# A decoder layer on one core: another order in cross-attention, later waits for constants, unread products at four stage edges, and a spread of the experts' combinations and scatters

### What does this kernel compute?

```python
x = x + _L0_attn_ref(_layernorm(x), w_q, w_k, w_v, w_o)          # softmax(q k^T / 8, causal) v, times w_o
x = x + _L0_xattn_ref(_layernorm(x), ctx, ctx, Wq, Wk, Wv)       # relu projections, softmax(q k^T / 4) v
# the last block:
nx = _rmsnorm(X, g1)
Q = (nx @ Wq.T).reshape(B, S, H, dk).transpose(0, 2, 1, 3)
Kc, Vc = nx @ Wkc.T, nx @ Wvc.T
X = X + (softmax(Q Kc^T / 8) Vc).reshape(B, S, d) @ Wo.T
xf = _rmsnorm(X, g2).reshape(-1, d)
rw = jax.nn.softmax(xf @ Wr.T + expert_bias, axis=-1)
topw, topi = jax.lax.top_k(rw, 2)
topw = jax.nn.softmax(topw, axis=-1)
shared = _swiglu(xf, sW1, sW2, sW3)
h = jax.nn.silu(jnp.einsum('td,efd->etf', xf, eW1)) * jnp.einsum('td,efd->etf', xf, eW3)
eo = jnp.einsum('etf,edf->etd', h, eW2)
return X + shared + jnp.einsum('te,etd->td', combine, eo)        # combine holds topw at topi
```

### What does the change do?

Five things are done. The two tables of cross-attention's places get other numbers, so that the same steps are put out in another order. In the third stage TensorE's wait for the constants moves from its start to the first scores, and VectorE's from its start to the first routing. Matrix products whose result nobody reads are put on TensorE at the start of self-attention, at the end of cross-attention, ahead of and behind the last products of the third stage's shared expert, and ahead of the experts' last products. In the experts four combinations instead of six are made with each of the last eight pairs, so that 32 instead of 48 are made in passing and the rest after the last pair; the eight scatters of the last sequence, two with each of the first four pairs before, go two each to pairs 0 and 1 and one each to pairs 4, 7, 10 and 13; and the first rows are transposed ahead of the loads of the first experts' numbers into registers.

```diff
@@ -82,6 +82,11 @@
             o = (kc * TT + t) * P
             m = eng.transpose(bank[:, :].bitcast(F16)[:, o:o + P], x16[:, t, kc * P:(kc + 1) * P], k.id16[:, :])
     return m
+
+
+def stay_busy(eng, bank, l, r, count):
+    for _ in range(count):
+        eng.matmul(bank, l, r, start=True, stop=True)
 
 
 def turned_view(bank):
@@ -587,6 +592,7 @@
                     project_next(2 * half + n)
 
         eng.wait_ge(k.ready, k.total)
+        stay_busy(eng, pp[1][:, 0:P], k.id16[:, :], k.id16[:, :], 76)
         side_by_side(over(weighted_values), over(scores), over(scores_for_max), over(projections, NU + 3), next_stage(),
                      project_last(range(NG - 1), END + SELF_LAST[0]), project_last(range(NG - 1, NG), END + SELF_LAST[1]))
 
@@ -952,55 +958,55 @@
 CROSS_TURN = 13.0
 CROSS_PLACE = {
-    ("PE", "S"): (0.314, 0.314, 1.544, 2.525, 2.525, 8.141, 8.141, 8.497, 8.497, 9.966, 9.966, 11.032, 11.343, 11.451, 12.805,
...
-    ("PE", "CT"): (-21.103, -21.103),
...
-    ("ACT", "V"): (18.596, 18.596),
...
+    ("PE", "S"): (-0.577, -0.577, 0.147, 1.896, 1.896, 5.668, 5.668, 7.478, 7.478, 8.681, 8.681, 9.81, 10.851, 10.851, 11.508,
...
+    ("PE", "CT"): (-23.762, -23.762),
...
+    ("ACT", "V"): (17.498, 18.218),
...
-    ("POOL", "CX"): (34.289,),
...
-    ("SP", "CX"): (2.323,),
...
+    ("POOL", "CX"): (19.241,),
...
+    ("SP", "CX"): (-13.688,),
...
 CROSS_BEGIN = {
-    ("PE", "CT"): (-16.511, -16.171),
...
-    ("ACT", "V"): (25.069, 25.069),
...
-    ("POOL", "CX"): (33.191,),
-    ("SP", "CX"): (-12.11,),
...
+    ("PE", "CT"): (-22.978, -22.978),
...
+    ("ACT", "V"): (23.793, 23.793),
...
+    ("POOL", "CX"): (-41.87,),
+    ("SP", "CX"): (-44.809,),
...
@@ -1310,6 +1316,8 @@
         eng.wait_ge(s_one, 64)
         eng.wait_ge(s_vones, 1)
         side_by_side(over(all_scores), over(values), over(shared_banks, NU + 1))
+        eng.wait_ge(s_e, SU * NU)
+        stay_busy(eng, pS[0][:, :], QT[1][0:KR, 0, 0:P], KT[1][0:KR, 0, :], 8)
 
     def cast_high(eng, b, h):
 
@@ -2176,6 +2184,8 @@
         def scores(b, i):
             pair, kc, par = i // TT, i % TT, b % 2
             if i == 0:
+                if b == 0:
+                    eng.wait_ge(s_pre, NPRE)
                 eng.wait_ge(s_nd, 32 * (b + 1))
             ks = slice(kc * P, (kc + 1) * P)
             for n in range(4):
@@ -2245,6 +2255,10 @@
                     m = eng.matmul(out[:, :], l, r, start=(n == 0), stop=(n == 5))
                     n += 1
             m.then_inc(signal, 1)
+
+        def idle_scores(count):
+            eng.wait_ge(s_e, 16 * B)
+            stay_busy(eng, pS[0][:, :], K[0][0:D, 0, 0:P], Q[0][0:D, 0, 0, :], count)
 
         def back(b):
             for h in range(2):
@@ -2271,6 +2285,8 @@
                 up_half(pb[1 - c], c, C, s_h3)
             for h in range(2):
                 yield at("PE", "O", b, h)
+                if b == B - 1 and h == 0:
+                    idle_scores(10)
                 eng.wait_ge(s_hh, 2 * b + h + 1)
                 eng.wait_ge(s_hhi, 2 * b + 2)
                 eng.wait_ge(s_hlo, 2 * b + 2)
@@ -2298,9 +2314,9 @@
                                skip_group_check=True)
             m.then_inc(s_rk, 1)
 
-        eng.wait_ge(s_pre, NPRE)
         eng.wait_ge(weights.split_done, ATT)
         side_by_side(over(back), over(route), over(sums), over(values), over(all_scores), over(front))
+        idle_scores(8)
 
     def scalar_program(eng):
         def norm(b):
@@ -2471,6 +2487,9 @@
             eng.tensor_copy(IF[:, :, :], I8[:, :, 0:2]).then_inc(s_r, 1)
             eng.wait_ge(s_r, NR * b + 6)
 
+            if b == 0:
+                eng.wait_ge(s_pre, NPRE)
+                eng.wait_ge(s_at, 8)
             after(eng, s_sent[b % 2], 128 * (b // 2))
             eng.tensor_scalar(N2[:, b % 2, :, 2 * C], back_at[:, :], float(2 * T * b), None, ALU.add).then_inc(s_mk, 1)
             eng.tensor_copy(N2[:, b % 2, :, 2 * C + 2], IF[:, :, 0]).then_inc(s_mk, 1)
@@ -2560,8 +2579,6 @@
         eng.memset(ones32[:, :], 1.0).then_inc(s_pre, 1)
         eng.memset(ones16[:, :], 1.0).then_inc(s_pre, 1)
         eng.memset(MR[:, :, :, :].rearrange("p a b t -> p (a b t)").bitcast(F32), 0.0).then_inc(s_pre, 1)
-        eng.wait_ge(s_pre, NPRE)
-        eng.wait_ge(s_at, 8)
         eng.wait_ge(head.s_bias, 16)
         side_by_side(over(back), over(route), over(sums), over(front), over(norm, 1), splits())
 
@@ -2746,7 +2763,8 @@
     returns = [(b, h * HT + t, n) for b in range(B) for h in range(2) for n in range(2) for t in range(HT)]
     R0 = groups[0].count * TT * 2
     FIRST_BACK = firsts[1] + XB + 2
-    PER = 6
+    PER = 4
+    IN_PASSING = 8 * PER // (2 * TT)
 
     TABLED = 3
     TAILS = Tables.STEPS // TABLED + XB + 2
@@ -2755,8 +2773,8 @@
 
         if p < firsts[1] + 2:
             return range(0)
-        lo = (p - firsts[1] - 2) * PER
-        return range(min(lo, R0), min(lo + PER, R0))
+        lo, most = (p - firsts[1] - 2) * PER, IN_PASSING * 2 * TT
+        return range(min(lo, most), min(lo + PER, most))
 
     def tensor_program(eng):
         expert = {}
@@ -2816,15 +2834,17 @@
                         i += 1
             m.then_inc(s_o, 1)
 
+        turn_rows(0)
         for h in range(2):
             expert_of(0, h)
-        turn_rows(0)
         for p in range(NP):
             hidden(p)
             if p >= 1:
                 turn_hidden(p - 1)
             if p >= 2:
                 make(p - 2)
+        eng.wait_ge(s_hh, NP - 1)
+        stay_busy(eng, pH[NP % 2][:, 0, :], xt[:, 0, 0, 0, 0, :], w13[0][:, 0, 0, :], 5)
         make(NP - 2)
         turn_hidden(NP - 1)
         make(NP - 1)
@@ -2917,7 +2937,7 @@
             if p >= 2:
                 for i in returns_at(p - 2):
                     combine(i)
-        for i in (*returns_at(NP), *range(R0, len(returns))):
+        for i in range(IN_PASSING * 2 * TT, len(returns)):
             combine(i)
 
     def gpsimd_program(eng):
@@ -2933,20 +2953,21 @@
                 eng.indirect_dma_start(out=back[:, :], out_offset=bass.IndirectOffsetOnAxis(ap=back_to[:, p % IB, h:h + 1], axis=0),
                                        in_=eo[:, p % EB, h, :], in_offset=None).then_inc(s_st[p % EB], 16)
 
-        def scatter(t):
+        def scatter(t, n):
 
             b = B - 1
-            for n in range(2):
-                eng.indirect_dma_start(out=groups[1].sent[:, :],
-                                       out_offset=bass.IndirectOffsetOnAxis(ap=sent_at[:, b % 2, n, t:t + 1], axis=0),
-                                       in_=N2[:, b % 2, t, :],
-                                       in_offset=None).then_inc(s_sent[b % 2], 16)
-
+            eng.indirect_dma_start(out=groups[1].sent[:, :],
+                                   out_offset=bass.IndirectOffsetOnAxis(ap=sent_at[:, b % 2, n, t:t + 1], axis=0),
+                                   in_=N2[:, b % 2, t, :],
+                                   in_offset=None).then_inc(s_sent[b % 2], 16)
+
+        last_rows = [(t, n) for t in range(TT) for n in range(2)]
+        scatters = {0: last_rows[0:2], 1: last_rows[2:4], 4: last_rows[4:5], 7: last_rows[5:6], 10: last_rows[6:7], 13: last_rows[7:8]}
         for p in range(NP + 2):
             if p < NP:
                 low(p)
-            if p < TT:
-                scatter(p)
+            for t, n in scatters.get(p, ()):
+                scatter(t, n)
             if p >= 2:
                 send_back(p - 2)
```

More of the change, by code:

```diff
@@ L954 @@
 CROSS_PLACE = {
-    ("PE", "S"): (0.314, 0.314, 1.544, 2.525, 2.525, 8.141, 8.141, 8.497, 8.497, 9.966, 9.966, 11.032, 11.343, 11.451, 12.805,
-                 12.805),
-    ("PE", "AV"): (8.298, 9.565, 9.992, 9.992, 12.778, 13.006, 14.166, 14.883),
-    ("PE", "TO"): (24.088, 24.088),
-    ("PE", "CT"): (-21.103, -21.103),
-    ("PE", "QK"): (-15.922, -15.922, -8.071, -3.644, -1.912, -1.912, 5.584, 5.769),
-    ("PE", "XT"): (-3.644, -3.644),
-    ("PE", "V"): (11.088, 18.117, 18.117, 22.429),
@@ L963 @@
[L963 to L969, removed]
-    ("ACT", "V"): (18.596, 18.596),
-    ("DVE", "MX"): (-22.691, -14.267, -14.267, -14.267, -9.691, -9.691, -9.691, -9.691, -9.691, -9.691, -9.691, -9.691, -9.691,
-                 -9.691, -9.691, -9.691),
@@ L973 @@
-    ("DVE", "OT"): (28.051,),
-    ("DVE", "XW"): (-26, -25.9),
[L975 to L979, removed]
-    ("POOL", "CX"): (34.289,),
-    ("SP", "NP"): (-13.195,),
-    ("SP", "CX"): (2.323,),
-    ("SP", "KQ"): (2.796, 22.634),
-    ("SP", "LD"): (16.763, 22.634, 22.811, 22.811),
+    ("PE", "S"): (-0.577, -0.577, 0.147, 1.896, 1.896, 5.668, 5.668, 7.478, 7.478, 8.681, 8.681, 9.81, 10.851, 10.851, 11.508,
+                 11.508),
@@ new lines @@
+    ("PE", "AV"): (6.556, 8.627, 8.627, 9.543, 11.093, 12.133, 13.014, 14.322),
+    ("PE", "TO"): (23.611, 23.611),
+    ("PE", "CT"): (-23.762, -23.762),
+    ("PE", "QK"): (-16.271, -16.271, -9.252, -5.433, -2.389, 3.562, 3.562, 5.8),
```

(49 more changed lines are left out.)

### What did one profiled run look like?

How to read it: one execution, slowest core, us unless ns; L and a number is a source line. 1 busy time by engine, 2 the same in 40 slices (tenths; PEclk the granted TensorE clock), 3 DMA queues, 4 the chain that set the end, 5 groups by cost and what they waited for, 6 DMA issues and landing times. The chain is left out here.

```text
span 1944.9 us, 46493 instructions
## 1 busy us (share of the span) xinstructions
PE 1752.6 (90%) x16808; PEld 990.7 (51%) x16808; DVE 1400.0 (72%) x3433; ACT 1174.9 (60%) x2285; POOL 1097.9 (56%) x1102
## 2 busy tenths in 40 slices
PE   5999999999999999979999999878899999779994
PEld 2666767667767677733333333222343344346663
DVE  5867666666776667466887787756799888657677
ACT  2756656666666666537887787763666666435552
POOL 2766666666666666635433443023667776646664
PEclk9999999999999999979999999897999999889998
DMA  6432323223332333413333322201001100224465
GB/s 199 106 67 67 67 57 67 65 60 72 75 71 63 70 75 69 68 51 55 66 67 66 66 57 35 42 12 33 23 28 56 60 32 26 88 68 133 118 212 196
DMA packets 102545, 141.36 MB, mean 73 GB/s; under 512 B 16400, under 2 KB 66352, under 8 KB 102320
## 3 DMA queue, kind: packets, MB, share of 16 engines
q1 hardware_dynamic: 95408, 119.44, 25.9%
q0 software_dynamic: 6912, 18.95, 2.8%
HBM read 53.77 MB, written 33.90 MB: 45 GB/s over the span
## 5 line engine op out<-in xcount | busy, mean ns | idle before, releaser
L821 POOL TENSOR_TENSOR a_P_lo<-a_PR,a_P_hi 128x384 f16<-128x384 f32 (+1 forms) x384 | 379.4, 1003 | 268.1 <-ACT a_PR L630 124.7
L1469 DVE TENSOR_REDUCE x_NM<-x_pm 128x1 f32<-128x512 f32 x512 | 322.5, 684 | 91.2 <-PE x_pm L1208 88.7
L739 DVE CUSTOM_DVE_ANT_0 a_pm<-a_pm,a_causal 128x128 f32<-128x128 f32 (+3 forms) x512 | 243.3, 511 | 131.4 <-PE a_pm L511 126.6
L1389 ACT ACTIVATE x_PR<-x_pS 128x512 f32<-128x512 f32 x512 | 281.6, 598 | 79.8 <-PE x_pS L1224 74.6
L630 ACT ACTIVATE a_PR<-a_pS 128x384 f32<-128x384 f32 (+1 forms) x384 | 202.1, 526 | 146.4 <-PE a_pS L535 143.8
L633 ACT ACTIVATE a_P_hi<-a_pS 128x384 f16<-128x384 f32 (+1 forms) x384 | 203.0, 529 | 26.7 <-PE a_pa L554 26.6
L1236 PE MATMUL x_pa<-x_PR,x_V 128*32 128x256 f32 x2048 | 163.1, 403 | 0.4 <-ACT x_PR L1389 0.4
L511 PE MATMUL a_pm<-a_KA,a_QA 128*128 128x128 f16 (+3 forms) x512 | 124.5, 303 | 38.6 <-issue 20.2
L533 PE MATMUL a_pS<-a_QA,a_KA 128*128 128x512 f16 (+3 forms) x512 | 152.8, 302 | 1.9 <-ACT a_P_hi L633 1.3
L534 PE MATMUL a_pS<-a_QB,a_KB 128*128 128x512 f16 (+3 forms) x512 | 148.6, 303 | 0.0
L552 PE MATMUL a_pa<-a_V_hi,a_P_hi 128*128 128x65 f16 x1280 | 135.8, 194 | 0.9 <-POOL a_P_lo L821 0.8
(11 more groups left out here) (410 smaller groups left out, 5007.3 us busy)
## 6 DMA issues: line engine op xcount, KB each, us to landing
a_QA<-a_nat_q_hi SPq DMA_DIRECT2D x128, 128.0 KB, 2.3
first_keys<-sent SPq DMA_DIRECT2D x80, 129.0 KB
a_KA<-a_nat_k_hi SPq DMA_DIRECT2D x64, 128.0 KB, 2.3
a_KA<-a_nat_k_lo SPq DMA_DIRECT2D x64, 128.0 KB, 2.4
a_QB<-a_nat_q_lo SPq DMA_DIRECT2D x64, 128.0 KB, 2.4
a_KB<-a_nat_k_hi SPq DMA_DIRECT2D x64, 128.0 KB, 2.3
e_ga<-back SPq DMA_DIRECT2D x16, 512.0 KB
first_keys<-in_w SPq DMA_DIRECT2D x12, 512.0 KB
```

What stands on the lines that cost most here:

```text
L739: eng.tensor_tensor_reduce(out=pm[i % 2][:, 0:n], in0=pm[i % 2][:, 0:n], in1=causal[:, T - n:T], scale=1.0, scalar=NEG, op0=ALU.add, op1=A ...
L821: eng.tensor_tensor(P16[1][:, m % RH, 0:n], PR[:, m % RF, 0:n], P16[0][:, m % RH, 0:n], ALU.subtract).then_inc(s_el, 1)
L1389: eng.activation(PR[:, kc, j, :], pS[i % 2][:, :], ACT.Exp, scale=SCALE).then_inc(s_e, 1)
L1469: eng.tensor_reduce(NM[:, v % 2, c:c + 1], ring_bank("max", v, n)[:, :], AX.X, ALU.max, negate=True).then_inc(s_red, 1)
```

### How fast was the old version?

| | before |
|---|---|
| median of 3 runs | 1943.97 us (1941.51 to 1946.72) |
| profiled execution: its own time | 1946.62 us |
| profiled execution: span | 1944.9 us |
| granted TensorE clock, mean | 0.96 |
| TensorE busy | 1752.6 us (90%) |
| VectorE busy | 1400.0 us (72%) |
| ScalarE busy | 1174.9 us (60%) |
| GpSimd busy | 1097.9 us (56%) |

### What was expected?

The prediction took TensorE as nearly full in cross-attention and VectorE as the limit in the experts' last eight pairs. Its terms, 3.5 + 1 + 2.5 + 4.5 + 0.5 = 12 us, gave 1932 us, range 1922 to 1941.

### Did it help?

The edit saved 1.8% of the run time.

| | before | after |
|---|---|---|
| median | 1943.53 us (1941.51 to 1946.72, 4 runs) | 1907.86 us (1905.66 to 1910.60, 4 runs) |
| ratio, 95% interval | 1 | 0.9818 (0.9801 to 0.9835) |
| profiled execution: its own time | 1946.62 us | 1905.66 us |
| profiled execution: span | 1944.9 us | 1903.9 us |
| granted TensorE clock, mean | 0.96 | 0.968 |

First the lines that answer to those shown of before.

The account below looks back on a forecast made before the run.

Parts of the forecast that it names:

- cross-attention's new order: Cross-attention's steps put out in another order: counted as 0 us, since TensorE is busy 46.84 of 50 us there.
- 6 us either way: Margin set around the 0 us for cross-attention's new order, as a worse order loses as easily.
- The rival that was named: Cross-attention's new order costs half a microsecond in each of 32 units, 16 us, ending at 1948 us; slower got 0.06.
- The edge to the third stage: Cross-attention to last stage: TensorE's 6.0 us wait for GpSimd's constants moves later, perhaps 3.5 us go; the rest is barrier.
- The clock at the edges: Unread products raise the clock: 1 us at the third stage's start, at most 1 us at the edge to the experts.
- the edge to the experts: First transposes stood 3.9 us behind register loads: transposing first hides about 2 us, warmer clock at most 1; 2.5 us counted.
- The experts: Last eight pairs, VectorE the limit: four combinations instead of six save 0.82 us a pair, 5.7 over seven; 4.5 net.
- the spread scatters: Scatters spread over the experts' pairs: put at 0.5 us together with the unread products at the start.
- What the tail gives back: After the last pair: the queue must store the sixteen postponed combinations' rows before fetching the last two batches, 1.2 us lost.
- What was priced from rows: All terms except cross-attention's new order: 3.5 + 1 + 2.5 + 4.5 + 0.5 = 12 us.

### Why was the prediction wrong?

**The main cause.** The change is faster mainly by one row of the tables that order cross-attention, the places of SyncE's loads. Put alone into the kernel before, this row took the time from 1938.5 to 1914.8 us (ratio 0.9871, 0.9842 to 0.9900) and cross-attention from 467.3 to 443.7 us; with it alone taken out of the changed kernel, 1931.7 us were left (0.9956 of before). Before, six loads of 128 KB for the next sequence stood in SyncE's queue ahead of the 4 KB row of maxima that the third unit of the running sequence needs; the new row lets the maxima go out behind three of them. In the trace of before TensorE waited for these maxima six times, 13.2 us in all, and with the one row changed not once.

**The clock added to the price.** Behind four of the six waits (2.06 to 3.63 us long) the granted clock was 0.83, 0.67, 0.83 and 0.57 over ten microseconds in which TensorE was busy 9.7 us or more; behind the two shorter ones (1.45 and 1.26 us) it stayed at 1.00. Ten microseconds at a mean clock c hold 10 x (1 - c) us less of TensorE's work: 1.7 + 3.3 + 1.7 + 4.3 = 11.0 us, an estimate that takes all of the work there to follow TensorE's clock. The starts of the units show less: beside the kernel with the one row changed, before falls behind by 21.9 us at and behind the six waits, 13.2 for the waits and 8.7 for what followed them. Another 2.1 us were lost at the third unit of the stage, where the wait was for loads of queries and not for the maxima. With the one row changed the stage was 23.6 us shorter; with the whole change it was 23.1 us shorter, and 4.4 us of waits for the maxima stayed.

**The step that failed: cross-attention's new order "can't be priced" and was counted as 0.** The prediction took TensorE's busy share of one stretch (46.84 of 50 us at clock 0.98) as a sign that the whole stage had little to give, and its 6 us either way come from no row. Of the 3.16 idle us of that very stretch 2.26 were one of the waits for the maxima. The list of waits of before had 13.3 us for them in two rows, and the change moves the row of places that governs them, one that the diff as printed leaves out: in SyncE's loads a place of 22.811 becomes 30.574, past the place of the third unit's maxima, which lies at 25.8 before and 23.95 after. Read together, these offer up to 13 us for the new order without the clock. The rival that was named, an order that costs half a microsecond in each unit, had the sign wrong. Behind the step stood the notion that an order is one thing: four engines' new places together were worth nothing (ratio 1.0001, 0.9977 to 1.0024, with SyncE's places left as before), and one queue's row 23.7 of the 27.9 us that both tables bring.

**The edge to the third stage: right.** 3.5 us were forecast for moving the wait for constants, which was 6.0 us long. Without any unread products it is 2.1 us, so 3.9 us went; with them it is 0.4 us, as the unread products stand in the rest. The stretch from the last unit of cross-attention to the third stage's first result went from 54.4 to 50.9 us in before and after, and from 55.8 to 51 us between other kernels with the old and the new edge, 3.5 to 5 us.

**The clock at the edges: nothing at two, more than counted at one.** A microsecond was counted for a warmer clock at the third stage's start. The clock there is 0.50 as before, and without any unread products the edge takes 51.0 against 50.9 us. At the start of self-attention the 76 unread products ran until 10.35 us and the clock was full at the next transposes, but TensorE was busy only 0.70 of the following 4.60 us, and its first projections ran at 0.53 of the clock again; the full pace (0.38 us a product instead of 0.63) was reached at 19.3 us with the 76 and at 18.9 us without. After, the windows of these two stretches:

```profile
11.00:15.60 4.60, 0.70 (x10) 0.45 (x8) 4.02 (x4) 0.87 (x2) 4.39 (x4) 1.00 1.10 349
15.60:19.00 3.40, 3.36 (x9) 1.32 (x10) 0.12 (x1) 0.60 (x1) 3.03 (x4) 0.53 1.10 347
```

At the edge to the experts 2.5 us were forecast, 2 for the transposes that go ahead and at most 1 for the clock. The edge went from 7.2 to 4.9 us, and to 5.3 without the unread products, so the transposes gave 1.9. There the unread products did raise the clock: it was 1.00 in the first 4.3 us of the experts' products, and 0.50 without them. This was worth 2.5 us, 0.4 at the edge and 2.1 in the products.

**The experts: right, a little small.** The products of the experts' first two matrices took 196.3 us before and 188.2 after, 8.1 us less against 5.7 for the combinations. Without the unread products it was 190.3 us, so about 2 us belong to those; in the last pairs a pair became 0.78 us shorter (5.68 to 4.90) where 0.82 was counted, which is 5.5 us over the seven pairs of the forecast. That the combinations did this is read from the traces: no run had them alone, nor the spread scatters. What the tail gives back was forecast as 1.2 us and is 1.7 us (26.5 to 28.2), but by another way. The stores ahead of the last fetch had been issued by 1885.8 us, and the last fetch went out only at 1890.3, when GpSimd's last rows had landed. One of GpSimd's indirect DMAs took 4.84 us while VectorE made the sixteen combinations. GpSimd's timeline, after:

```profile
1880.08 0.98 POOL L2953 DMA_INDIRECT back<-e_eo,e_back_to  x1 [0.30 <-issue]
1881.36 4.84 POOL L2953 DMA_INDIRECT back<-e_eo,e_back_to  x1 [0.31 <-issue]
1886.51 0.96 POOL L2953 DMA_INDIRECT back<-e_eo,e_back_to  x1 [0.30 <-issue]
```

The sixteen ran from 1878.96 to 1885.37. The longest of the 80 such DMAs before took 1.255 us. The Trainium skill (SBUF — State Buffer, section SBUF: two separate sides) has VectorE and GpSimd share one pair of ports, which a VectorE operation with two SBUF inputs, as a combination is, holds against a GpSimd operation that reads SBUF. By that the trace agrees only in part: one of the DMAs stalled and ended 0.8 us behind the sixteen, another ran through beside them in 0.98 us. No run shows that the port is the cause.

**The sum.** What was priced from rows, 12 us, measured 0.42 to 0.44%, some 8 us with an interval of 3 to 14, so it was not what failed. The order of cross-attention, set at zero, measured 27.9 us with both tables alone (1938.5 to 1910.5), 23.7 of them by the one row.

### What carries over to other kernels?

Read the list of waits together with the order of each DMA queue: a transfer of a few KB that a whole stage waits for loses to bulk loads that happen to be issued ahead of it, and one swap in the queue's order can be worth more than a new order of all the engines, as here. Price a wait of TensorE with what the clock does behind it, from the window after each wait; here six waits of 13.2 us in all cost some 22 us. When a stage has a large sum of short waits for one name and the diff moves that name's queue, don't set it at zero because it can't be priced exactly: its waits are the first estimate of the price.

### What did the runs show of the hardware?

A row of 2 x 2 KB issued at 1239.65 us with nothing around it, in before, had moved its bytes by 1242: the view of the DMA queues over 1234 to 1250 us, in 40 slices of 0.4 us, has them in slices 18 to 20.

```profile
GB/s 0 0 0 0 0 0 0 0 0 0 0 0 0 0 0 0 0 5 1 5 0 0 0 0 0 0 0 0 0 0 0 0 0 0 0 0 41 0 0 0
```

Behind six loads such a row let the scores go 5.6 us after its issue. The same view of before over 1218 to 1234 us, where that row was issued at 1223.55, has one unbroken stretch of bytes from slice 10 to slice 24, up to 1227.6 us:

```profile
GB/s 338 190 28 20 26 20 0 0 0 146 218 220 149 123 97 154 110 110 146 97 126 138 93 51 0 0 0 0 0 0 41 0 0 0 0 0 0 0 0 0
```

In the kernel with the one row of places changed the view over 1197 to 1213 us has the row, issued at 1201.14, in slices 15 and 16 (1202.6 to 1203.4 us), between the three loads ahead of it and the three behind:

```profile
GB/s 307 169 23 26 5 0 0 54 266 230 131 138 105 62 3 5 54 264 228 192 131 92 64 0 0 0 0 0 0 0 0 0 0 0 0 0 0 0 0 0
```

The Trainium skill (DMA: Bandwidth & Descriptors, section Queues, rings and completion order) says that each DMA engine takes the descriptors of a queue in the order of its ring; these three views agree with a row that comes behind what was issued before it.

Why the clock fell behind some waits and not behind others the runs don't settle. The length of the wait alone doesn't decide it: in the kernel with all places but SyncE's the clock stayed at 1.00 in the ten microseconds behind a wait of 2.70 us, and in the changed kernel with the loads put back it was 0.83 behind one of 1.27 us.
